# ELU feature maps of an attention and feed-forward layer: query half heads placed by VectorE's closing operation instead of by transfers, and the map as a maximum

**Trace summary.** The page is one execution under the profiler, slowest core; times in us unless marked ns, Lnnn a source line. Parts: engine busy times, 40 slices in busy tenths (PEclk is TensorE's granted clock), DMA queues, the critical chain, the costliest instruction groups (busy, mean ns, idle before and its releaser), DMA issues. The chain is left out here.

```text
span 1224.5 us, 16075 instructions
## 1 busy us (share of the span) xinstructions
PE 1198.1 (98%) x6014; PEld 1006.0 (82%) x6014; DVE 741.2 (61%) x1272; ACT 550.4 (45%) x1061; POOL 497.9 (41%) x403
## 2 busy tenths in 40 slices
PE   8899999999999999999998999999999999999997
PEld 7788888888888788888887878888888878888876
DVE  8656564645575556556564366677556655566568
ACT  5554555545545545455545433332323332333332
POOL 5433442514455425243235444342434653333415
PEclk9999999999999999999999999999999999999999
DMA  7231322222334223222133322121113321111211
GB/s 232 74 86 37 85 69 52 78 52 70 89 92 121 69 61 87 65 76 68 35 80 111 112 60 82 38 70 35 53 52 104 112 78 43 53 52 43 60 44 69
DMA packets 50349, 90.31 MB, mean 74 GB/s; under 512 B 6496, under 2 KB 6752, under 8 KB 50272
## 3 DMA queue, kind: packets, MB, share of 16 engines
q1 hardware_dynamic: 50272, 89.29, 25.8%
HBM read 64.09 MB, written 8.39 MB: 59 GB/s over the span
## 5 line engine op out<-in xcount | busy, mean ns | idle before, releaser
L1244 POOL TENSOR_TENSOR w_lo<-stage,w_hi 128x512 fp32r<-128x512 f32 x96 | 129.6, 1364 | 258.9 <-ACT w_hi L802 258.1
L510 PE MATMUL bank_q<-x_hi,w_hi 128*128 128x512 f32 x436 | 175.2, 402 | 1.3 <-DVE scratch L1025 1.3
L512 PE MATMUL bank_q<-x_lo,w_hi 128*128 128x512 f32 x436 | 171.3, 393 | 0.0
L511 PE MATMUL bank_q<-x_hi,w_lo 128*128 128x512 f32 x436 | 170.7, 392 | 0.0
L1244 POOL TENSOR_TENSOR big_lo<-hidden,big_hi 128x512 fp32r<-128x512 f32 x30 | 69.0, 2319 | 192.8 <-ACT big_hi L922 192.8
L913 ACT ACTIVATE scratch<-hidden 128x512 f32<-128x512 f32 x64 | 40.6, 634 | 206.9 <-DVE hidden L1165 206.9
L1244 POOL TENSOR_TENSOR big_lo<-q_rows,big_hi 128x1024 fp32r<-128x1024 f32 x31 | 76.3, 2460 | 77.4 <-ACT big_hi L844 77.2
L1062 DVE TENSOR_SCALAR small<-bank_od 128x4 f32<-128x4 f32 x61 | 9.7, 159 | 153.5 <-PE bank_od L636 97.5
L511 PE MATMUL bank_y<-wout_hi,a_lo 128*128 128x512 f32 x256 | 100.6, 393 | 0.0
L512 PE MATMUL bank_y<-wout_lo,a_hi 128*128 128x512 f32 x256 | 100.6, 393 | 0.0
L510 PE MATMUL bank_y<-wout_hi,a_hi 128*128 128x512 f32 x256 | 100.5, 393 | 0.0
(11 more groups left out here) (333 smaller groups left out, 3022.4 us busy)
## 6 DMA issues: line engine op xcount, KB each, us to landing
q_rows<-scratch SPq DMA_DIRECT2D x124, 128.0 KB, 2.3
x_rows<-x SPq DMA_DIRECT2D x48, 256.0 KB, 3.0
stage<-wq SPq DMA_DIRECT2D x32, 256.0 KB, 2.8
stage<-wo SPq DMA_DIRECT2D x32, 256.0 KB, 2.7
stage<-wg SPq DMA_DIRECT2D x32, 256.0 KB, 2.7
stage<-wu SPq DMA_DIRECT2D x32, 256.0 KB, 2.8
stage<-wd SPq DMA_DIRECT2D x32, 256.0 KB, 2.7
x<-x_rows SPq DMA_DIRECT2D x16, 256.0 KB, 2.6
```

Of the source, the lines that this page charges most:

```text
L510: pe.matmul(ps, whi, xhi, start=first, stop=False, skip_group_check=True)
L511: pe.matmul(ps, wlo, xhi, start=False, stop=False, skip_group_check=True)
L512: return pe.matmul(ps, whi, xlo, start=False, stop=last, skip_group_check=True)
L1244: return pool.tensor_tensor(dst, full, hi.bitcast(F32), ALU.subtract)
```

**Old kernel.**

| what | us |
|---|---|
| median of 3 runs (1225.1 to 1226.18) | 1226.01 |
| span of the profiled execution | 1224.5 |
| TensorE busy (98%) | 1198.1 |
| VectorE busy (61%) | 741.2 |
| ScalarE busy (45%) | 550.4 |
| GpSimd busy (41%) | 497.9 |
| ScalarE's idle time before Exp on queries that a transfer ended, 31 times | 75.1 |
| TensorE busy in 0 to 60 | 52.35 |
| TensorE busy in 400 to 700 | 293.83 |

**Reference program.**

```python
# x: (2, 1024, 512), 16 query heads, 4 key/value heads of 128
q, k, v = x_ln @ Wq.T, x_ln @ Wk.T, x_ln @ Wv.T        # split into heads
q = q * cos + rotate_half(q) * sin                     # rotate_half swaps the two halves of 64 of a head
k = k * cos + rotate_half(k) * sin
qf, kf = elu(q) + 1, elu(k) + 1
# causal linear attention, step by step over the sequence:
state += kf[:, None] * v[None, :];  z += kf
out = (qf @ state) / (qf @ z + 1e-6)
x = x + layernorm(out @ Wo.T)
h = silu(layernorm(x) @ w_gate) * (layernorm(x) @ w_up)
x = x + layernorm(keep_2_largest_of_4(h) @ w_down)
```

**Change tried.** The four transfers of each pair, their semaphores and all waits for them go. VectorE's rotation now closes with an operation that also adds 1, so that `part` holds q + 1; ScalarE takes Exp of `part` with a bias of -1, from the half heads as they lie, and writes no Relu. VectorE closes with max(q + 1, min(Exp, 1)) in four operations of 64 partitions by 512 in place of one of 128 by 1024; each reads a half head at its old place and writes it to its new one. The keys get the same map in one operation of 128 by 512 as before. The two waits on the free `whole` buffer move from the transfers to the closing operation.

```diff
@@ -204,7 +204,7 @@
 
         Wh = [w_hi[:, i, :] for i in range(6)] + [Kh[:, :], Uh[:, :]]
         Wl = [w_lo[:, i, :] for i in range(6)] + [Kl[:, :], Ul[:, :]]
-        mhalf, sign = small[:, 0:1], small[:, 3:4]
+        mhalf, minus, sign = small[:, 0:1], small[:, 1:2], small[:, 3:4]
         Dh = [D0h[:, :], Ah[:, :, :].rearrange("p c d -> p (c d)"), D2h[:, 0:W]]
         Dl = [Dk[:, :], Al[:, :, :].rearrange("p c d -> p (c d)"), Dv[:, :]]
         stat = [small[:, 4 + 6 * i:10 + 6 * i] for i in range(4)]
@@ -225,13 +225,6 @@
             if j == 1:
                 return psOD, Y[:, 0:2, :], Y[:, 2:4, :], Q[:, 1, :, :]
             return psQ, M1, M2, Q[:, j % 4, :, :]
-
-        def pair_landed(gate, j):
-            if j == 1:
-                gate.wait_ge(ld_xb, 64)
-            else:
-                gate.wait_ge(ld_xq, 64 * (j if j else 1))
-
 
         def pool_lows(j):
             return j if j else 1
...
@@ -433,17 +424,6 @@
                 g.wait_ge(pool_add, ADDS.index(job) + 1)
                 to = x1 if kind == "res" else out
                 sp.dma_start(to[b, t * P:(t + 1) * P, :], xr[:, i % RING_R, :]).then_inc(st_row[i % RING_R], 16)
-
-            def pair_rows(j):
-                _, part, _, whole = pair_of(j)
-                g.wait_ge(dve_x, j + 1)
-                if j > 3:
-                    g.wait_ge(pool_fl, pool_lows(j - 4))
-                    g.wait_ge(pe_pv, 4 * (j // 2 - 1))
-                for h in range(2):
-                    for a in range(2):
-                        sp.dma_start(whole[a * HALF:(a + 1) * HALF, h, :],
-                                     part[h * HALF:(h + 1) * HALF, a, :]).then_inc(ld_xb if j == 1 else ld_xq, 16)
 
             def tables(a):
                 half = slice(a * W, (a + 1) * W)
...
@@ -823,8 +798,7 @@
 
             def key_terms(p):
                 g.wait_ge(dve_kx, p + 1)
-                act.activation(Ek, xk, ACT.Exp)
-                act.activation(xk, xk, ACT.Relu).then_inc(act_ke, 1)
+                act.activation(Ek, xk, ACT.Exp, bias=minus).then_inc(act_ke, 1)
 
             def key_split(p):
                 g.wait_ge(dve_kf, p + 1)
@@ -832,10 +806,9 @@
                 copy(Kh[:, :], xk).then_inc(act_kh, 1)
 
             def query_terms(j):
-                _, _, grown, whole = pair_of(j)
-                pair_landed(g, j)
-                act.activation(grown, whole, ACT.Exp)
-                act.activation(whole, whole, ACT.Relu).then_inc(act_qe, 1)
+                _, part, grown, _ = pair_of(j)
+                g.wait_ge(dve_x, j + 1)
+                act.activation(grown, part, ACT.Exp, bias=minus).then_inc(act_qe, 1)
 
             def query_split(j):
                 p = j // 2
@@ -1016,7 +989,6 @@
                 if j == 1:
                     g.wait_ge(pe_xt, 4)
                 elif j > 1:
-                    pair_landed(g, pair_before(j))
                     g.wait_ge(dve_f, pair_before(j) + 1)
                 dve.tensor_tensor(part, banks[:, :, :], cosb[:, a:a + 1, :].to_broadcast([P, 2, W]),
                                   ALU.mult).then_inc(dve_q, 1)
@@ -1027,12 +999,20 @@
             def rotate_sum(j):
                 _, part, turned, _ = pair_of(j)
                 g.wait_ge(dve_q, 3 * (j + 1))
-                dve.tensor_tensor(part, part, turned, ALU.add).then_inc(dve_x, 1)
+                dve.scalar_tensor_tensor(part, part, 1.0, turned, ALU.add, ALU.add).then_inc(dve_x, 1)
 
             def query_sum(j):
-                _, _, grown, whole = pair_of(j)
+                _, part, grown, whole = pair_of(j)
                 g.wait_ge(act_qe, j + 1)
-                dve.scalar_tensor_tensor(whole, grown, 1.0, whole, ALU.min, ALU.add).then_inc(dve_f, 1)
+                if j > 3:
+                    g.wait_ge(pool_fl, pool_lows(j - 4))
+                    g.wait_ge(pe_pv, 4 * (j // 2 - 1))
+                for a in range(2):
+                    for h in range(2):
+                        of, to = slice(h * HALF, (h + 1) * HALF), slice(a * HALF, (a + 1) * HALF)
+                        ins = dve.scalar_tensor_tensor(whole[to, h, :], grown[of, a, :], 1.0, part[of, a, :],
+                                                       ALU.min, ALU.max)
+                ins.then_inc(dve_f, 1)
 
             def rotate_keys(p):
                 a = p % 2
@@ -1045,11 +1025,11 @@
                                          ALU.mult).then_inc(dve_k2, 1)
                 g.wait_ge(dve_k1, p + 1)
                 g.wait_ge(dve_k2, p + 1)
-                dve.tensor_tensor(xk, xk, rotk, ALU.add).then_inc(dve_kx, 1)
+                dve.scalar_tensor_tensor(xk, xk, 1.0, rotk, ALU.add, ALU.add).then_inc(dve_kx, 1)
 
             def key_sum(p):
                 g.wait_ge(act_ke, p + 1)
-                dve.scalar_tensor_tensor(xk, Ek, 1.0, xk, ALU.min, ALU.add).then_inc(dve_kf, 1)
+                dve.scalar_tensor_tensor(xk, Ek, 1.0, xk, ALU.min, ALU.max).then_inc(dve_kf, 1)
 
             def slot_a(s):
                 tick = tick_a(s)
@@ -1197,6 +1177,7 @@
 
             dve.memset(Sf, 1.0).then_inc(dve_const, 1)
             dve.memset(mhalf, -0.5)
+            dve.memset(minus, -1.0)
             dve.memset(sign[0:HALF, :], -1.0)
             dve.memset(sign[HALF:P, :], 1.0)
             dve.memset(Tn[:, 0:4], 0.0).then_inc(dve_const, 1)
```

More of the change, by code:

```diff
@@ L301, in build @@
         st_end = sem("st_end")
-        ld_xq = sem("ld_xq")
-        ld_xb = sem("ld_xb")
         act_wh = sem("act_wh")
@@ L472, in _ @@
             load_piece(7)
-            pair_rows(0)
             load_piece(8)
@@ L478, in _ @@
                 load_piece(k)
-            pair_rows(1)
             for k in range(OPEN, OPEN + 2):
                 load_piece(k)
-            pair_rows(2)
             for k in range(OPEN + 2, RING_W + OPEN):
@@ L486, in _ @@
                 tick = tick_a(i) if kind == "a" else tick_f(i)
-                if kind == "a" and i % 2 == 0 and 0 < i <= 58:
-                    pair_rows((i + 4) // 2)
                 for job in at(tick, lambda j: sum_tick(*j) + 2, ADDS[:-TT]):
```

**Effect.** Run time went up by 3.0%.

The kernel after takes 1262.12 us (median of 4 runs, 1260.47 to 1262.78), the kernel before, run beside it, 1225.55 us (1224.43 to 1226.18). The ratio is 1.0298, 95% interval 1.0284 to 1.0313: 36.6 us slower.

A forecast was written before the change was run, and what follows sets the result against it. TensorE, busy 98% of the span, was taken to set the time. Gains of 2 us in the opening and 2 us in the attention slots, less 1 us of loss, gave about 3 us less: 1223 us, range 1218 to 1228.

The forecast's parts named there:

- The price of the four operations: VectorE's query closing: 2.7 us in place of 1.22, about 1.5 us more per pair, some 45 us over 31 pairs.
- The overlap: In slots that map keys, VectorE's longer closing hides behind its 1.32 us wait and ScalarE's spare time; 1 us loss.
- The row that gave it away: In the opening, the earlier first pair should part GpSimd's subtraction from VectorE's key closing, 2.85 us there, 0.68 us later.
- The gain: TensorE gets back about 2 of 2.5 us of opening waits and about 2 of 6.9 us waiting for quotients.
- The opening: TensorE's two opening waits, for the second pair's low parts and the next rotation: about 2 of 2.5 us back.
- The named way to a slower kernel: Key slots: VectorE lacks room, 7.5 us lost against 4 gained, about 1229.5 us; slower by over 0.2%: chance 0.14.

**Why the prediction was wrong.**

Forecast were 1223 us and 1218 to 1228; measured were 1262.12 us. The main cause of the 36.6 us is that closing a pair of queries in four operations takes VectorE 2.78 us in place of 1.22, and that this brings the closing of the keys to just behind GpSimd's subtraction of the queries, where it is held: it takes 2.73 to 2.88 us in place of 0.68 in 14 of 16 blocks of keys. With nothing but the order changed, so that the keys are closed ahead of that subtraction, the kernel took 1234.52 us: 27.6 us, beside a loss of 36.6, hang on this meeting.

- *The price of the four operations* was right only where nothing met them: four times 0.68, or 2.7 us, were forecast, and 2.78 measured in the slots that also close keys. In 15 other slots the four took 3.76 to 3.89 us beside GpSimd's subtraction of the keys, and VectorE's busy time rose by 87.3 us in all, the held closings of keys included, where some 45 had been forecast. An operation on 64 partitions of 512 elements takes 0.686 us (median), one on 128 partitions 0.68. The Trainium skill's page "VectorE: DVE Perf Modes", in its section on the TRN2 errata, gives (N + 151) / 0.96 ns for a 32-bit addition of two tensors (tensor_tensor) with N elements per partition. By it, an estimate for the operation here, which also reads two tensors, four of 512 take 2763 ns and one of 1024 takes 1224 ns; the trace agrees where nothing met them, with 2.78 and 1.22 us.
- *The overlap is the step that failed: "nearly all of it is hidden; I put down 1 us of loss"*, said of the longer closing on VectorE. With the four operations put together into one (the placement left out) the kernel took 1212.31 us, so dividing the closing costs 49.8 us, not 1. In that kernel the keys are closed 0.04 to 0.06 us ahead of GpSimd's subtraction, so the 49.8 us contain the meeting. The forecast held 1.5 us of new work against the 1.32 us that VectorE still waited in one slot. It left out that a longer operation also moves what comes behind it on the other engines. Before, ScalarE was still busy when the queries were closed (at 424.22 us) and cast them at 424.63; GpSimd began at 425.76, the closing of the keys at 425.38. After, ScalarE stood ready and cast at once; GpSimd came 1.17 us behind the closing of the queries, the keys, with two operations of VectorE in between, 1.24 us behind it. A slot then needed 1.56 + 2.19 = 3.75 us more where 1.32 were free, and TensorE's wait for the quotients rose from 6.9 to 26.2 us.
- *The row that gave it away* was read for the gain alone. In the opening of the kernel before, the closing of the keys took 2.85 us beside a subtraction of GpSimd. The forecast took this as a loss that the change would mend in the opening, as it did (0.91 us in the kernel after), and did not ask where else the two could come to meet. The Trainium skill's page "SBUF — State Buffer", section "Who interferes with whom", states that a VectorE operation with two SBUF inputs contends with a GpSimd operation that reads SBUF, that the ports they share are an exclusive lock, and that the order of issue decides which of the two blocks. The traces agree in both orders: 0.07 us behind GpSimd, VectorE's operation took 2.87 us; 0.04 us ahead of it, VectorE's took 0.69 us and GpSimd's 2.91 us in place of 2.39.
- *The meeting without the rest of the change*: in the kernel before, with the closing of the keys held back so that it came 0.04 us ahead of GpSimd, the time was 1229.60 us; held back 0.56 us more, so that it came behind GpSimd and took 2.41 us, 1247.45 us. How much of the 17.9 us between them is the 0.56 us alone is not shown.
- *The gain* was right in its sign and put too low: 4 us from the transfers and the Relu, where the kernel with an undivided closing is 13.7 us faster than before. The terms were parts of TensorE's waits as listed. Left out were the matmuls at a lower clock behind such waits: in the first 60 us the granted clock goes from 0.97 to 1.00 in that kernel, and over the profiled execution TensorE's busy time falls by 5.5 us beside 8.8 us of idle time.
- *The opening* was forecast to gain 2 us, and with the undivided closing the first slot's product with the mask does start 2.2 us earlier than before. In the kernel after it starts 3.6 us later: the four operations of the second pair met GpSimd as well, together they took 6.73 us (one operation took 1.21 before), and TensorE stood 5.2 us where it had stood 1.2.
- *The named way to a slower kernel*, that VectorE has no room in slots that map keys and 1 us reaches TensorE in half of 15 such slots (1229.5 us), was the right place; it was priced without the meeting.

What stays open: with the keys closed first, the kernel is still 22.2 us behind the one with the undivided closing. In the profiled executions it is 9.7 us behind at the third slot's product with the mask, with the 5.2 us wait among them, and 23.9 us at the last slot's. So the rest arises in the slots, where TensorE waits 4.7 us for the quotients and 2.6 us for their low parts. There the closing of the queries still takes 2.78 us, and in 15 slots 3.77 to 4.24 us beside GpSimd, in place of 1.22. The longer closing itself and this second meeting may cost the rest; no run separated them.

**What to carry to other kernels.**

Before an operation of VectorE is made longer, look at what runs on GpSimd just behind it: a lead of 0.04 us or a lag of 0.06 us decided here over about 2 us in each block. Several short operations in place of a long one also let GpSimd's come in between: the undivided closing began 0.05 us ahead of GpSimd's subtraction of the keys and was done in 1.22 us, and of the four the second took 1.68 us beside it. Dividing this operation over partitions saved nothing: it took 0.69 us for 64 partitions by 512, 0.68 for 128 by 512 and 1.22 for 128 by 1024. So a rearrangement into four operations of half the height cost more than twice the undivided one. When a slot has little room left, it is worth changing the order inside it before the work: moving the closing of the keys two operations ahead gave back 27.6 us.

**What the runs showed of the hardware.**

- Who begins first is served first. Begun 0.04 us ahead, VectorE's operation took 0.69 us and GpSimd's 2.91; begun 0.52 us behind, VectorE's took 2.41 and GpSimd's 2.39. That 0.04 us decides between the two was not expected.
- A wait of TensorE can cost more than its length: 3.92 us of idleness were followed by some 5 us of matmuls at 0.63 us in place of 0.39 (granted clock 0.66 from 410.88 to 420.91 us, 1.00 from 432.73 to 441.00). Not every wait did: behind one of 2.89 us the granted clock was 1.00 (241.66 to 250.00 us). In the kernel after, the same 6014 matmuls kept TensorE busy for 12.9 us more, of 36.5 us in the span.
